# Result banks, fp32 tiles and order of the shared feed-forward in a kernel that joins a graph layer and a mixture of experts

## The chip, the cores and the metric

One core of a Trainium2 chip runs the whole program as one launch. The metric is device time of one execution in microseconds (us), lower is better. The engines are TensorE (PE in the profile; its weight loads are PEld), VectorE (DVE), ScalarE (ACT), GpSimd (POOL) and SyncE (SP, which issues transfers). Each runs its own list of instructions in order and waits for others at counters (semaphores). Products land in eight result banks of 128 x 512 fp32 values, which DVE and ACT read.

## The reference

Input x has 8 x 1024 tokens of width 128, adj is 1024 x 1024.

```python
x = x + gnn(layernorm(x), adj)          # two dense layers with batch norms
x = x + ffn(layernorm(x))

def ffn(x, Wr, W1s, b1s, W2s, b2s, W1p, b1p, W2p, b2p):      # F = 512, E = 8, K = 2
    shared = gelu(x @ W1s + b1s) @ W2s + b2s
    rw = softmax(x @ Wr)
    topw, topi = top_k(rw, K)
    topw = topw / sum(topw)
    mask = sum(one_hot(topi, E) * topw[..., None], axis=-2)
    h = gelu(einsum('bsd,edf->bsef', x, W1p) + b1p)
    priv = einsum('bsef,efd->bsed', h, W2p) + b2p
    return shared + einsum('bsed,bse->bsd', priv, mask)
```

## The kernel before, in words

The graph layer fills the first 204 us or so and isn't touched. Then the 8192 tokens are 16 tiles (t = 0 to 15, NT) of 512 tokens, four blocks of 128 each (BT), and two halves of eight tiles (HT). For each tile the program does three things.

- **Residual.** ACT applies the last batch norm (`affine`), PE turns the tile back to rows (`turn_back`, into bank t % 2), DVE adds it to x and takes the statistics (`x2_steps`); POOL computes the inverse roots for 16 blocks at a time (`row_roots`, L461). Ten tiles are done ahead (AHEAD); the other six stand between the halves.
- **Rows and choice.** DVE writes the normed rows (`rows_out`, L954), ACT their fp16 high part (`pay_high`, L627), DVE the low part (`pay_low`, L961). PE transposes both parts (`rows_t`, L1288, eight transposes into one bank, 5 or 6 by turns), ACT copies them out (`turned`, L632), PE forms the router's products (`logits`, into bank 7). After eight tiles DVE chooses the two experts (`choose`, from L990), ACT takes one exponential (`exponentials`, L636), PE forms ranks by products with triangular matrices (`ranks`, L1303, bank 6), DVE writes the weights (`weigh`, from L1011) and the places (`place`, from L1024).
- **Shared feed-forward.** PE: first product (`shared_up`, four chunks of three fp16 passes, L1190 to L1192; banks 2 and 3 for tiles 0 to 3, later 0 to 3). ACT: gelu. PE: second product, into a result bank. DVE: `shared_out` (L1083) adds it to the residual. The first WHOLE = 6 tiles are whole: the gelus are kept in fp32 (`gelus_whole`, L643) and the second product is fp32 (`whole_down`, four blocks at L1324 and L1326, always bank 4). The others are parted: ACT runs each gelu twice, fp32 and fp16 (`gelus_parted`, L653), DVE forms the low part (`shared_low`, L1078), PE multiplies in three fp16 passes (`parted_down`, banks 4 and 5 by turns). Parted tiles run in loops over pairs.

The orders are written out by hand, one for each engine. Behind the second half's place, DVE does tile 6's low parts and result, then the tables of the routed stage (`make_tables`) and a bias (`cut_bias`), then the next tiles. POOL sends the rows of all 64 blocks by one indirect transfer each (`dispatch`, L521), in the order of the blocks: those of tile t wait until `ffn_out` tells that shared_out(t) is done, and those of a half until `route_ready`; two `row_roots` stand among the first twelve. SP loads the tiles of the routed stage when all 64 have landed (`dispatched`). The routed stage (two phases of 39 tiles of 256 rows) follows and isn't touched.

Counters start with credit: `ffn_out`, `down_done` and `x2_done` with RING = 2, `gelu_done` and `lo_done` with FC = 4. So a wait for `ffn_out` of t + RING asks for shared_out(t - 1), and one of t + 1 for shared_out(t - 2).

## Time and profile before

| | |
|---|---|
| time, median of 3 runs | 655.79 us (655.79 to 656.97) |
| the profiled execution's own time | 656.68 us |
| its span, first to last instruction | 654.7 us |
| PE busy | 536.6 us, 82% of the span |
| DVE busy | 434.9 us, 66% |
| ACT busy | 348.5 us, 53% |
| POOL busy | 313.9 us, 48% |
| mean granted TensorE clock | 0.92 |

Times in rows count from the start of the span. The shares are means over stages with different limits; the stages that the change touches lie between 205 and 382 us, and there the starts, the idle time ahead of an instruction and what ended it tell more than the shares. Ends of matmuls are modelled, so that the start of the next one is the better mark. The granted clock is given in parts of full speed, 1.0 for 2.4 GHz and 0.5 for 1.2 GHz.

### The profile page before, as it was taken

The numbers are of one execution on the slowest core, as the hardware profiler recorded it, in microseconds if no ns is written. First come the engines' busy times: TensorE is split into PE (matmuls) and PEld (weight loads), VectorE is DVE, ScalarE is ACT, GpSimd is POOL, SyncE is SP. The second block draws the span as 40 slices with busy tenths as digits, with TensorE's granted clock in tenths as the row PEclk, the third lists the DMA queues.
The fourth block names the chain that finished last, engine by engine and source line by source line (L and its number), as shares of the span: only waits on it lengthen the run. The fifth ranks groups of instructions, "written<-read, shape, count | busy, mean of one in ns | idle before, by whom it ended". The sixth has DMA issues, their size and how long they took to land.

```text
span 654.7 us, 16865 instructions
## 1 busy us (share of the span) xinstructions
PE 536.6 (82%) x4899; PEld 388.4 (59%) x4899; DVE 434.9 (66%) x1057; ACT 348.5 (53%) x664; POOL 313.9 (48%) x284
## 2 busy tenths in 40 slices
PE   5939999997795596777879738999999399999991
PEld 3514344443333375565557627888888288898990
DVE  2977997544468969857866417677777077687780
ACT  4711132222674583374669526666676077676760
POOL 4435699100000302841356724677666436676774
PEclk9959999999797599898879959999999699999996
DMA  7940144803400000210193238999995156656630
GB/s 257 315 152 19 47 146 142 243 17 128 176 0 1 1 2 25 75 56 28 50 305 103 105 86 205 228 198 187 223 228 154 44 128 134 139 126 127 141 90 0
DMA packets 100339, 79.10 MB, mean 121 GB/s; under 512 B 49258, under 2 KB 90659, under 8 KB 100275
## 3 DMA queue, kind: packets, MB, share of 16 engines
q1 hardware_dynamic: 90962, 56.99, 34.3%
q0 software_dynamic: 9312, 21.26, 11.4%
q8 instruction: 39, 0.64, 0.4%
q14 instruction: 26, 0.20, 0.1%
HBM read 34.04 MB, written 36.72 MB: 108 GB/s over the span
## 4 chain that ended last, share of the span: by engine, by line
PE 52%; DVE 17%; issue 9%; DMA 6%; POOL 5%; ACT 5%; SPq 2%; ACTq 1%; POOLq 0%; DVEq 0%
PE bank L1191 13%; PE bank L1190 13%; PE bank L1192 12%; PE bank L1264 4%; PE bank L1234 3%; PE bank L1326 3%; DMA region<-first_rows 2%; POOL result L538 2%; POOL first_rows L521 2%; DVE st L777 1%; DVE region L758 1%; DMA second_rows<-store 1%; DVE st L915 1%; ACT region L698 1%; DVE store L820 1%
## 5 line engine op out<-in xcount | busy, mean ns | idle before, releaser
L1190 PE MATMUL bank<-region 128*128 (+3 forms) x1288 | 306.5, 261 | 45.7 <-DMA region<-first_rows 15.6
L1191 PE MATMUL bank<-region 128*128 (+3 forms) x1288 | 310.3, 262 | 0.1
L1192 PE MATMUL bank<-region 128*128 (+3 forms) x1288 | 309.4, 261 | 0.0
L698 ACT ACTIVATE region<-bank,vec 128x256 f32<-128x256 f32 x312 | 130.0, 471 | 102.7 <-PE bank L1192 72.8
L1190 PEld LDWEIGHTS bank<-region 128*128 128x128 f16 (+1 forms) x1288 | 127.9, 99 | 80.8 <-issue 53.3
L1136 DVE TENSOR_TENSOR region<-region 128x512 f16<-128x512 f32 x156 | 108.1, 693 | 86.4 <-ACT region L707 74.4
L1191 PEld LDWEIGHTS bank<-region 128*128 128x128 f16 (+1 forms) x1288 | 127.9, 99 | 29.8 <-issue 7.0
L1192 PEld LDWEIGHTS bank<-region 128*128 128x128 f16 (+1 forms) x1288 | 128.3, 100 | 28.7 <-issue 2.4
L529 POOL DMA_INDIRECT second_rows<-store x78 | 81.3, 1043 | 52.9 <-DVE store L1158 33.6
L538 POOL DMA_INDIRECT result<-store x78 | 81.5, 1046 | 49.2 <-DVE store L1158 26.7
L521 POOL DMA_INDIRECT first_rows<-store,idx x48 | 48.3, 1007 | 50.1 <-DVE store L1083 37.6
L582 ACT ACTIVATE region<-bank,vec 128x512 f32 (+1 forms) x32 | 21.9, 686 | 56.5 <-PE bank L1234 56.5
L653 ACT ACTIVATE region<-bank,vec 128x512 f32<-128x512 f32 x80 | 47.0, 721 | 7.1 <-DVE region L1078 7.0
L707 ACT ACTIVATE region<-region 128x512 f16<-128x512 f32 x78 | 49.4, 633 | 0.3 <-ACT region L698 0.2
L1158 DVE SCALAR_TENSOR_TENSOR store<-bank,store 128x128 f32<-128x128 f32 x156 | 47.0, 344 | 3.5 <-PE bank L1192 3.5
L461 POOL TENSOR_TENSOR rstd<-sm,mhalf 128x8 f32<-128x8 f32 (+1 forms) x12 | 25.0, 2092 | 44.7 <-DVE sm L772 44.7
L461 POOL TENSOR_TENSOR bna<-bnv,mhalf 128x2 f32<-128x2 f32 (+1 forms) x2 | 1.3, 640 | 84.4 <-DVE bnv L877 46.2
L1264 PE MATMUL bank<-store,w2t 128*128 128x512 f32 x64 | 31.9, 645 | 7.8 <-ACT store L608 7.0
L1078 DVE TENSOR_TENSOR region<-region 128x512 f16<-128x512 f32 x40 | 26.9, 688 | 15.5 <-ACT region L653 15.4
L1412 PE MATMUL bank<-region,ones 128*128 x156 | 34.3, 220 | 2.2 <-DVE store L1158 1.3
L521 POOL DMA_INDIRECT first_rows<-region,idx x16 | 16.3, 1022 | 38.6 <-DVE store L1035 34.2
L1147 DVE CAST region<-region 128x512 f16<-128x512 f32 x78 | 34.3, 440 | 0.0
(183 smaller groups left out, 701.8 us busy)
## 6 DMA issues: line engine op xcount, KB each, us to landing
store<-first_rows SPq DMA_DIRECT2D x39, 260.0 KB
store<-second_rows SPq DMA_DIRECT2D x39, 132.0 KB
weights_cut<-wprep SPq DMA_DIRECT2D x9, 512.0 KB, 3.1
region<-weights_cut SPq DMA_DIRECT2D x1, 4608.0 KB, 14.4
region<-in_adj SPq DMA_DIRECT2D x8, 512.0 KB, 7.6
store<-in_x SPq DMA_DIRECT2D x8, 512.0 KB, 7.8
first_rows<-trash SPq DMA_DIRECT2D x15, 260.0 KB
second_rows<-trash SPq DMA_DIRECT2D x15, 260.0 KB
```

Source lines behind the costliest of these rows:

```text
L521: pool.indirect_dma_start(xs, bass.IndirectOffsetOnAxis(idx[:, blk:blk + 1], 0), pay[blk // PB][:, blk % PB * RW:(blk % PB + 1) * RW], Non ...
L529: pool.indirect_dma_start(xs2, bass.IndirectOffsetOnAxis(row[:, AT:AT + 1].bitcast(i32), 0), row, None, bounds_check=E * RCAP - 1, oob_is_ ...
L538: pool.indirect_dma_start(out, bass.IndirectOffsetOnAxis(row[:, WHO - D:WHO - D + 1].bitcast(i32), 0), row[:, 0:D], None, bounds_check=TOK ...
L653: ins = nc.scalar.activation(o[:, c * T:(c + 1) * T], bank[c][:, :], ACT.Gelu, bias=vec[:, VEC["b1s"][0] + c:VEC["b1s"][0] + c + 1], scale ...
L698: nc.scalar.activation(h32[:, 2 * T * u + c * TR:2 * T * u + (c + 1) * TR], bank[2 * u + c // 2][:, c % 2 * TR:(c % 2 + 1) * TR], ACT.Gelu ...
L707: nc.scalar.activation(hb_hi[r % RING4][:, 0:2 * TR], h32[:, 2 * T * u:2 * T * u + 2 * TR], ACT.Copy).then_inc(hi_a, 1)
L1136: tt(hb_lo[r % RING4][:, w], h32[:, 2 * T * (r % 2) + w.start:2 * T * (r % 2) + w.stop], hb_hi[r % RING4][:, w], ALU.subtract).then_inc(lo ...
L1158: ins = stt(y, bank[4 + r % RING4][:, j * D:(j + 1) * D], row[:, j, weight:weight + 1], y, ALU.mult, ALU.add)
L1190: mm(o, lh, rh, start=start, stop=False)
L1191: mm(o, lh, rl, start=False, stop=False)
L1192: return mm(o, ll, rh, start=False, stop=stop)
L1264: ins = mm(bank[u][:, :], w2t[:, w], hr[u][:, g * T:(g + 1) * T], start=g == 0, stop=g == HG - 1)
```

## The change

Shared tiles use banks 4 and 5 by turns, whole ones too, and a whole tile's second product waits for the result of the tile before the last. The row transposes have bank 6 alone, so that each but the first waits until ACT has copied the one before it. Eight tiles are whole, and four pairs are parted. In both halves first products stand ahead of the wait for ranks on PE: tile 2's ahead of ranks(0), and those of tiles 6 and 7 ahead of ranks(1). shared_out(2) moves in between DVE's residual steps. Results 6 and 7 stand behind place(1) on DVE, ahead of tile 8's low parts, and the tables stand behind the result of tile 8 (WHOLE) instead of 6. ACT runs the gelus of tiles 6 and 7 ahead of the second exponential.

```diff
-WHOLE = 6
+WHOLE = 8
@@ ACT, turned(t)
-                nc.scalar.activation(both, bank[5 + t % 2][:, :].bitcast(f16).rearrange("p (s n) -> p s n", s=2), ACT.Copy).then_inc(xt_out, 1)
+                nc.scalar.activation(both, bank[6][:, :].bitcast(f16).rearrange("p (s n) -> p s n", s=2), ACT.Copy).then_inc(xt_out, 1)
@@ ACT, main order
             turned(NT - 1)
+            gelus_whole(6)
+            gelus_whole(7)
             exponentials(1)
             with act.Fori(WHOLE // 2, NT // 2) as i:
@@ DVE
-            def shared_out(b_, t):
+            def shared_out(t):
                 v.wait_ge(down_done, t + 1 + RING)
-                stt(residual(t), four(bank[b_][:, :]), 1.0 / WSCALE, residual(t), ALU.mult, ALU.add).then_inc(ffn_out, 1)
+                stt(residual(t), four(bank[4 + t % 2][:, :]), 1.0 / WSCALE, residual(t), ALU.mult, ALU.add).then_inc(ffn_out, 1)
@@ DVE, main order
-            x2_steps(AHEAD, NT)
-            shared_out(4, 2)
+            x2_steps(AHEAD, AHEAD + 3)
+            shared_out(2)
+            x2_steps(AHEAD + 3, NT)
             v.wait_ge(pool_pow, BATCH + 6)
             rows_out(HT)
...
             weigh(1)
             place(1)
+            shared_out(6)
+            shared_out(7)
             for c in range(FC):
                 shared_low(0, WHOLE, c)
             shared_step(0, WHOLE)
@@ PE, rows_t(t)
                 pe.wait_ge(pay_l, t + 1)
-                if t >= 2:
-                    pe.wait_ge(xt_out, t - 1)
-                o = bank[5 + t % 2][:, :].bitcast(f16)
+                if t:
+                    pe.wait_ge(xt_out, t)
+                o = bank[6][:, :].bitcast(f16)
@@ PE, whole_down(t)
                 if 0 in blocks:
                     pe.wait_ge(gelu_done, FC * (t + 2))
-                    pe.wait_ge(ffn_out, t + RING)
+                    pe.wait_ge(ffn_out, t + 1)
                 for j in blocks:
-                    o = bank[4][:, j * D:(j + 1) * D]
+                    o = bank[4 + t % 2][:, j * D:(j + 1) * D]
@@ PE, main order
             whole_down(1)
+            shared_up(2)
             ranks(0)
-            shared_up(2)
             turn_back(AHEAD + 2)
...
             whole_down(5, (2, 3))
+            shared_up(6)
+            shared_up(7)
+            ranks(1)
+            whole_down(6)
+            whole_down(7)
             shared_up(WHOLE)
-            ranks(1)
             shared_up(WHOLE + 1)
-            pe.wait_ge(ffn_out, WHOLE + RING)
             parted_down(0, WHOLE)
```

The order of instructions on PE at the row transposes of tiles 0 and 1, at the start of the first half: before, then now. The rows give the line, the operation, what is written from what, and the counters waited for; region1 holds the rows, bank 7 takes the router's products.

```order
L1288 MATMUL bank5<-region1 128x128 [waits pay_l,wall_loaded,wr_cut]
L1288 MATMUL bank5<-region1 128x128 x7
L1288 MATMUL bank6<-region1 128x128 [waits pay_l]
L1288 MATMUL bank6<-region1 128x128 x7
L1190 MATMUL bank7<-wr_hi,region2 128x8 [waits xt_out]
```

```order
L1293 MATMUL bank6<-region1 128x128 [waits pay_l,wall_loaded,wr_cut]
L1293 MATMUL bank6<-region1 128x128 x7
L1293 MATMUL bank6<-region1 128x128 [waits xt_out,pay_l]
L1293 MATMUL bank6<-region1 128x128 x7
L1195 MATMUL bank7<-wr_hi,region2 128x8 [waits xt_out]
```

Both tiles' transposes now go to bank 6, and tile 1's wait for the copy (`xt_out`) as well as for its rows.

The order on PE from ranks(1) on, behind the second half's rows: before, then now. The products of 128x512 are first products, those of 128x128 blocks of fp32 second products; region2 holds gelus and transposed rows, region1 weights.

```order
L1303 MATMUL bank6<-wprep,upto16 128x512 [waits oh_ready]
L1304 MATMUL bank6<-wprep,ones16 128x512
L1305 MATMUL bank7<-wprep,ones16 128x16
L1190 MATMUL bank0<-region2,region1 128x512 [waits gelu_done]
L1191 MATMUL bank0<-region2,region1 128x512
L1192 MATMUL bank0<-region2,region1 128x512
```

```order
L1308 MATMUL bank6<-wprep,upto16 128x512 [waits oh_ready]
L1309 MATMUL bank6<-wprep,ones16 128x512
L1310 MATMUL bank7<-wprep,ones16 128x16
L1329 MATMUL bank4<-gw1,ones16 128x128 [waits ffn_out,gelu_done]
L1331 MATMUL bank4<-region1,region2 128x128 x4
L1329 MATMUL bank4<-gw1,ones16 128x128
L1331 MATMUL bank4<-region1,region2 128x128 x4
L1329 MATMUL bank4<-gw1,ones16 128x128
L1331 MATMUL bank4<-region1,region2 128x128 x4
L1329 MATMUL bank4<-gw1,ones16 128x128
L1331 MATMUL bank4<-region1,region2 128x128 x4
L1329 MATMUL bank5<-gw1,ones16 128x128 [waits ffn_out,gelu_done]
```

Behind the ranks stood tile 7's first product; now the fp32 second products of tiles 6 (bank 4) and 7 (bank 5) stand there, and both first products ahead.

The order on ACT from the last copy of transposed rows to the second exponential: before, then now.

```order
L632 ACTIVATE region2<-bank6 128x2x512 [waits row_t]
L636 ACT_TABLE_LOAD
L636 ACTIVATE wprep<-wprep 128x32 [waits exp_in]
L684 UNCONDITIONAL_BRANCH
L684 ISA
```

```order
L632 ACTIVATE region2<-bank6 128x2x512 [waits row_t]
L643 ACTIVATE region2<-bank0,vec 128x512 [waits up_done,down_done]
L643 ACTIVATE region2<-bank1,vec 128x512 [waits up_done]
L643 ACTIVATE region2<-bank2,vec 128x512 [waits up_done]
L643 ACTIVATE region2<-bank3,vec 128x512 [waits up_done]
L643 ACTIVATE region2<-bank0,vec 128x512 [waits up_done,down_done]
L643 ACTIVATE region2<-bank1,vec 128x512 [waits up_done]
L643 ACTIVATE region2<-bank2,vec 128x512 [waits up_done]
L643 ACTIVATE region2<-bank3,vec 128x512 [waits up_done]
L636 ACT_TABLE_LOAD
L636 ACTIVATE wprep<-wprep 128x32 [waits exp_in]
```

Eight gelus now stand between the copy and the exponential's table load.

## Rows read from the trace of the kernel before

**Rows 1.** The chain that ended last: start, duration (us), engine, what, line.

```profile
225.86 1.03 PE bank L1288 x8
228.59 1.28 ACT L643
...
232.44 0.62 PE bank L1288 x8
...
269.01 0.69 DVE region L1083
...
366.80 1.16 POOL first_rows L521
...
380.92 2.56 DMA first_rows<-store,idx
```

**Rows 2.** Timeline, POOL: start, duration, line, operation, count, idle before and releaser.

```profile
355.82 1.16 POOL L521 DMA_INDIRECT first_rows<-store,idx  x1 [0.98 <-DVE store L1083]
```

**Rows 3.** Timeline, PE, row transposes of tile 1.

```profile
224.07 1.04 PE L1288 MATMUL bank<-region 128*128 128x128 f16 x8 [0.65 <-DVE region L961]
```

**Rows 4.** Timeline, ACT, copies of the transposed rows of tiles 0, 1, 3.

```profile
223.54 1.02 ACT L632 ACTIVATE region<-bank 128x1024 f16<-128x1024 f16 x1 [1.02 <-PE bank L1288]
...
225.23 1.02 ACT L632 ACTIVATE region<-bank 128x1024 f16<-128x1024 f16 x1
...
231.55 1.02 ACT L632 ACTIVATE region<-bank 128x1024 f16<-128x1024 f16 x1
```

**Rows 5.** Timeline, PE and DVE, ranks(0) and their reader.

```profile
251.96 0.39 PE L1303 MATMUL bank<-wprep,upto 128*128 128x512 f16 x1 [3.43 <-DVE wprep L1004]
...
253.48 0.69 DVE L1024 TENSOR_TENSOR wprep<-bank,vrows 128x512 f32<-128x512 f32 x1
```

**Rows 6.** Timeline, PE, blocks of fp32 second products (tile 2, then 3).

```profile
258.63 0.22 PE L1324 MATMUL bank<-gw,ones 128*128 128x128 f16 x1
...
259.63 0.22 PE L1324 MATMUL bank<-gw,ones 128*128 128x128 f16 x1
...
269.84 0.22 PE L1324 MATMUL bank<-gw,ones 128*128 128x128 f16 x1 [4.13 <-DVE region L1083]
```

**Rows 7.** Timeline, POOL, DVE and PE, middle of the second half's rows.

```profile
274.96 3.09 POOL L461 TENSOR_TENSOR rstd<-sm,mhalf 128x16 f32<-128x16 f32 x1
...
278.59 1.14 DVE L954 TENSOR_SCALAR wprep<-store,mean,rstd 128x128 f32<-128x128 f32 x4
...
281.44 0.62 PE L1288 MATMUL bank<-region,store 128*128 128x128 f16 x8 [1.28 <-DVE store L961]
...
282.78 0.23 PE L1324 MATMUL bank<-gw,ones 128*128 128x128 f16 x1 [0.44 <-ACT region L643]
```

**Rows 8.** Timeline, PE and DVE, from tile 5's second product to the weights.

```profile
294.40 0.23 PE L1324 MATMUL bank<-gw,ones 128*128 128x128 f16 x1 [0.44 <-ACT region L643]
...
296.23 0.31 PE L1324 MATMUL bank<-gw,ones 128*128 128x128 f16 x1
...
298.53 0.42 DVE L990 TENSOR_REDUCE wprep<-bank 128x32 f32<-128x256 f32 x1 [5.53 <-PE bank L1192]
...
306.86 0.39 PE L1303 MATMUL bank<-wprep,upto 128*128 128x512 f16 x1 [3.75 <-DVE wprep L1004]
...
307.30 0.18 DVE L1011 TENSOR_SCALAR wprep<-wprep 128x32 f32<-128x32 f32 x1
```

**Rows 9.** Timeline, DVE and ACT, tables, low parts and a pair's gelus.

```profile
319.06 0.17 DVE L1041 CAST vrows<-vrows 128x16 int32<-128x16 f32 x1
...
328.95 1.27 DVE L1078 TENSOR_TENSOR region<-region 128x512 f16<-128x512 f32 x2
...
338.50 9.35 ACT L653 ACTIVATE region<-bank,vec 128x512 f32<-128x512 f32 x16
```

**Rows 10.** Stretches: us, busy time of engines (instructions), PE clock, DMA share, GB/s.

```profile
294.40:298.30 3.90, 3.90 (x28) 3.83 (x29) 0.00 (x0) 2.14 (x2) 0.70 (x1) 0.56 0.21 73
308.00:311.00 3.00, 3.00 (x9) 1.14 (x8) 2.93 (x12) 1.32 (x3) 2.39 (x3) 0.53 0.25 89
```

More of the change, by code:

```diff
@@ L1130, in _ @@
             shared_step(0, NT - 2)
-            shared_out(5, NT - 1)
+            shared_out(NT - 1)
             def low(g, r, n):
```

10 lines of the change are left out of this document (5 added, 5 removed).

## The prediction, made before the changed kernel ran

> **What bounds the kernel now.** I read the chain of waits first. Its late part is a run of POOL's row transfers: from 366.80 to 380.92 twelve of them leave back to back, and then the last one lands [rows 1]. The loads of the routed stage wait for all 64 (the two waits on dispatched in the sync program), so what stands behind, some 273.8 us of the 654.7 us span, moves as a block, and the change doesn't touch it. The question is when the last transfer leaves. Next I read POOL alone: at 355.82 it had been idle 0.98 us and was released by the DVE line that adds a shared tile to the residual [rows 2]. From there to the next such start, 366.80 [rows 1], a pair of parted tiles takes 10.98 us. The end is thus set by the rate of the parted pairs and by when they start. That start I followed back: DVE's tables and bias from 319.06 to 328.95 [rows 9], the second half's choice at 298.53 [rows 8], and before it the stage of rows, where the same chain runs through TensorE's row transposes of tiles 2 and 4 and through the shared result at 269.01 [rows 1]. Everything below is a shift of one of these marks.
>
> **One bank for the row transposes (costs in the first half).** Before, tile 1's transposes began at 224.07, while ScalarE still read tile 0's bank: that copy runs from 223.54 for 1.02 us [rows 3, 4]. Now they wait for its end, 224.56, and some 0.06 of signal: 224.62, 0.55 late. Tile 1's copy began 1.16 after its transposes (225.23 against 224.07) [rows 3, 4], so now it begins at 225.78 and ends at 226.80; tile 2's transposes begin at 226.86 instead of 225.86 [rows 1], 1.00 late. The chain leads from these to tile 0's first products, the table load at 228.59, the gelus, the next rows and tile 4's transposes at 232.44 [rows 1], so the 1.00 is kept. At tile 4 the wait bites again: tile 3's copy, at 231.55 before [rows 4], ends at 233.57, and the transposes begin at 233.63, now 1.19 late. From there TensorE has work between the transposes; I allow 0.06 more at tile 7. The first half's choice, its ranks and POOL's first transfer come **1.25 later**. Bounds: 0.55 if tile 2's wait were absorbed, 2.5 if TensorE, whose transposes here run at half the later speed (1.04 in [rows 3], 0.62 at tile 4 in [rows 1]), kept the low clock for longer.
>
> The Trainium skill, PSUM — Partial Sum Buffer, section Summary: rules for kernel authors, says that where PSUM is read while a matmul runs, the matmul should target a different bank; that speaks against this part. It names no time. By it, taken to its end, the sum would be that of the second rival below; by the rows above, 1.25.
>
> **Products ahead of ranks(0) (nothing).** TensorE sat idle for 3.43 us before the ranks at 251.96 [rows 5]; now tile 2's four products stand there. The last two of them wait for gelus that themselves wait for a table load, so the ranks may start up to about 0.5 later than the shifted 253.2. DVE reads them only at 253.48 + 1.25 = 254.7 [rows 5], after the weights, 1.5 after the ranks' start, of which their three products fill little more than half a microsecond. Without that cover it would cost the 0.5. The products gain nothing: tile 2's second product waits for the transposed results, and these for DVE's place step.
>
> **Two result banks (gain in the second half, then cut).** TensorE sat idle for 4.13 us before tile 3's second product at 269.84, released by DVE's shared result of tile 2 [rows 6], on the chain at 269.01 [rows 1]. With banks 4 and 5 in turn it needs tile 1's result only, long done. It starts behind its gelus, about 267.3 with the 1.25, is over at about 271.3, and the row transposes of tile 8, which stood behind it, are no longer held. Moving shared_out(2) between the residual steps puts it into time in which DVE waited. By these alone the stage of rows would begin about 2.4 earlier. But **what is late next** is POOL: its root for tiles 12 to 15 stands behind twelve transfers and ends at 274.96 + 3.09 = 278.05 [rows 7], and these start 1.25 later. So the rows of tile 12 begin at 279.30 or a little after (278.59 before), take 1.1 [rows 7], and hold the low part of tile 11 behind them on DVE: 280.4, plus some 0.65 (1.27 for two such parts [rows 9]), and tile 11's transposes at 281.1 instead of 281.44 [rows 7]. The idle of 0.44 before 282.78, where TensorE waited for gelus [rows 7], is then gone (ScalarE is ahead): with the 0.34, tile 4's second product starts some 0.8 earlier, up to 0.9 by the overlap at the end of the small products in front of it; I take 0.85. TensorE is busy from there to tile 14, and one bank costs 0.18 at tile 15, which the wait for the gelus of tile 5 hides (0.44 again [rows 8]). Tile 5's product, 294.40 before [rows 8], starts at about 293.55. Its two blocks ran 1.83 each at the low clock (0.56 granted) [rows 8, 10], against 1.00 at the high one [rows 6]. If they run high, the second choice starts 0.85 + 2 x 0.83 = 2.5 earlier; if one of them does, 1.68; if none, 0.85. The trace doesn't tell which; I take the middle: **1.65 earlier**, 296.9 instead of 298.53.
>
> **Eight fp32 tiles.** Counted from the start of the second choice (0 = 298.53 before):
> - Before: tables start at 20.5, first low part behind them at 30.4 (319.06 and 328.95 [rows 9]).
> - Now TensorE fills its wait for the ranks, 3.75 before [rows 8], with eight products instead of four. The ranks start at 8.33 (306.86) and end half a microsecond later: 8.8. Two fp32 tiles follow, eight blocks of 1.00 [rows 6]: 16.8. Then the three passes of tile 8's first product and the signal, 0.75 (one such pass shows 0.39 with its tail [rows 5], so 0.4 to 1.2): 17.55. Table load, 1.28 [rows 1], which stands in front of every pair: 18.85. Sixteen gelus of tiles 8 and 9, 9.35 [rows 9]: 28.2. The last low part and the result of tile 8, 0.63 each by the two in [rows 9]: 29.5. Tables and bias, 9.89 as before: 39.4.
> - So the mark comes 9.0 later, and one pair fewer follows: 10.98 less [rows 1, 2]. **Net 2.0 earlier.**
>
> On DVE the two new results stand ahead of the low parts of tile 8; both are over by 17.6, and the first low part can't begin before 20, so they are covered. On ScalarE the exponential now stands behind eight gelus. Now it comes at about 9.4 (last product 7.0, gelu, then the table load that used to run while ScalarE waited), so DVE's weights, at 8.77 before (307.30 [rows 8]), start some 0.65 later, and so do place, the ranks' readers and POOL's second half. That costs nothing as long as place ends before the second fp32 tile, 16.8: it ends near 13.3, 3.5 to spare; and POOL then still has tiles 6 and 7 of the first half to send. Were the cover gone, the 0.65 would be the price. POOL itself: tiles 9 to 15 are seven times four transfers of 1.28 (366.80 to 380.92 is 11 steps [rows 1]), some 36 us from tile 9's result on, against 42 that the pairs allow. It isn't the bound, but a further whole tile would come near.
>
> **Sum.** -1.65 - 2.0 = -3.65 us. It is made on the profiled execution (656.68; span 654.7), which lies 0.89 above the median, 655.79; from the median: **652.1**.
>
> **Rivals.**
> - **The clock falls over the fp32 tiles (slower).** After the 3.75 idle before ranks(1), TensorE went on at the high clock for a moment and was granted 0.53 in 308 to 311 [rows 8, 10]. If that happens under tiles 6 and 7, each block costs 0.83 more, all eight 6.6, all on the chain: +3.0, 658.8. It beats the gain from the fifth block on (3.65 / 0.83 = 4.4). Against it: the idle shrinks to about 1.3, since eight products fill it, and TensorE is dense from there to 19. Two to five low blocks, or the fall elsewhere together with a first half that is 2.5 late, make the no-change case: about 655.5.
> - **One bank costs at every tile (slower).** If each of the seven waits of the first half showed the whole copy, 1.02 + 0.06, that is 7.6 instead of 1.25; POOL's root carries the other 6.3 into the second choice: +2.7, 658.5. Against it: at tiles 3, 5 and 6 the products between the transposes are longer than the copy, and the copies follow at some 2.6 a tile (231.55 - 223.54 for three) [rows 4], above the 1.8 to 2.2 that transposing and copying in turn take. This is the rule of the Trainium skill named above, taken to its end; the rows bear it out for tiles 1, 2 and 4 only.
> - **The second half gains nothing (less fast).** POOL's roots or a longer low clock in the first half eat all that the second bank gives: only the pair is left, -2.0, 653.8.
> - **The clock stays up (faster).** Tile 5's product runs high and the products around the tables, too, lose less to the low clock: -4.6 to -5.5, about 650.8.
>
> **How the numbers follow.** Chances: the forecast 0.55, less fast 0.10, clock stays up 0.10; no change 0.15; slower 0.10 (clock over the tiles 0.07, bank at every tile 0.03). A measurement of this kernel tells about 0.2%, 1.3 us, from no change, so faster 0.75, same 0.15, slower 0.10. The range leaves out the slower cases and the tails: from -5.8 (650.0) to -0.1 (655.7).
>
> **What would show it.** Right: idle time of some 0.5 before tile 1's and tile 2's transposes, released by ScalarE's copies; the first POOL transfer near 258.0 (1.25 late); no wait of tile 3's second product for DVE; the root's end near 279.3 with DVE's rows of tile 12 directly behind it; choice to tables 29.5 (20.5 before), then two tiles fewer; the last POOL issue near 377.3. Wrong: a granted clock near 0.5 during tiles 6 and 7; a choice to tables of more than 31; DVE or TensorE waiting for place; a first transfer later than 259.

## The result, and the profile after

The changed kernel took 652.66 us (median of 14 runs, 651.01 to 655.19) against 656.28 for the kernel before beside it (14 runs, 654.4 to 660.28): a ratio of 0.9948, 95% interval 0.9934 to 0.9962, about 3.6 us faster. The forecast was 652.1. Run a second time it gave 651.05 against 655.41, ratio 0.9924 (0.9898 to 0.9949); the recorded ratio is not the plain quotient of those medians, which is 0.9934, so the second gain is 4.4 us by the medians and 5.0 by the ratio. The profiled execution took 652.09 us with a span of 650.3. Line numbers after are up to 5 higher than before.

The chain that ended last, after (start, us, engine, what, line; compare [rows 1]):

```profile
272.24 1.59 POOL first_rows L521
274.13 1.44 POOL first_rows L521
275.58 2.95 POOL rstd L461
278.56 1.28 DVE wprep L956 x4
...
281.31 1.29 PE bank L1331 x8
282.71 1.81 PE bank L1331 x8
...
363.27 1.16 POOL first_rows L521
...
377.38 2.46 DMA first_rows<-store,idx
```

Before, the middle of this chain ran through TensorE and the shared result of tile 2; now it runs through POOL: transfers, then the root, then the rows of tile 12. That is the "late next" of the prediction. Two of the transfers took 1.59 and 1.44 us; in the trace of before the last ones ahead of the root took 0.96 to 1.04. The last one leaves at 377.38, forecast 377.3, against 380.92 [rows 1]. That near hit is partly luck: this execution reached its first row transposes 1.92 us earlier (220.49 against 222.41), in a stage that the change doesn't touch. Counted from there, the last transfer leaves 1.62 earlier than in the trace of before.

TensorE's timeline, after, at the row transposes of tiles 1, 2 and 4 (start, us, what, and in brackets the idle time ahead and what ended it):

```profile
222.80 1.01 PE L1293 MATMUL bank<-region 128*128 128x128 f16 x8 [1.29 <-ACT region L632]
225.10 1.01 PE L1293 MATMUL bank<-region 128*128 128x128 f16 x8 [0.99 <-ACT region L632]
...
231.93 0.61 PE L1293 MATMUL bank<-region,store 128*128 128x128 f16 x8 [0.22 <-ACT region L632]
```

All three wait for ScalarE's copy, 1.29, 0.99 and 0.22; at tile 1, [rows 3] had 0.65 of another wait.

TensorE after, from the first half's ranks to tile 3's second product (compare [rows 5, 6]); L1308 is the ranks, L1329 opens each fp32 block:

```profile
252.21 0.38 PE L1308 MATMUL bank<-wprep,upto 128*128 128x512 f16 x1
256.71 0.63 PE L1277 MATMUL bank<-ident_sb,region 128*128 128x128 f32 x4 [3.89 <-DVE store L912]
257.18 0.22 PE L1329 MATMUL bank<-gw,ones 128*128 128x128 f16 x1
258.46 0.31 PE L1329 MATMUL bank<-gw,ones 128*128 128x128 f16 x1
260.38 0.31 PE L1329 MATMUL bank<-gw,ones 128*128 128x128 f16 x1
...
267.24 0.23 PE L1329 MATMUL bank<-gw,ones 128*128 128x128 f16 x1 [0.34 <-ACT region L643]
268.26 0.22 PE L1329 MATMUL bank<-gw,ones 128*128 128x128 f16 x1
269.26 0.22 PE L1329 MATMUL bank<-gw,ones 128*128 128x128 f16 x1
```

The wait ahead of the ranks (3.43 in [rows 5]) is gone, and one of 3.89 stands behind them. Tile 2's blocks are then 1.28 and 1.92 apart instead of 1.00. Tile 3's product waits 0.34 for its gelus instead of 4.13 for DVE [rows 6], and its blocks are 1.00 apart.

Rows of tile 12 and tile 5's product after (DVE and TensorE; compare [rows 7, 8]):

```profile
278.56 1.28 DVE L956 TENSOR_SCALAR wprep<-store,mean,rstd 128x128 f32<-128x128 f32 x4 [1.45 <-POOL rstd L461]
...
280.33 0.62 PE L1293 MATMUL bank<-region,store 128*128 128x128 f16 x8 [2.26 <-DVE store L963]
...
294.33 0.23 PE L1329 MATMUL bank<-gw,ones 128*128 128x128 f16 x1 [0.18 <-ACT region L643]
295.34 0.22 PE L1329 MATMUL bank<-gw,ones 128*128 128x128 f16 x1
...
296.83 0.42 DVE L992 TENSOR_REDUCE wprep<-bank 128x32 f32<-128x256 f32 x1 [3.90 <-PE bank L1197]
```

From the second choice on (TensorE, DVE and POOL; compare [rows 2, 8, 9]):

```profile
305.19 0.39 PE L1308 MATMUL bank<-wprep,upto 128*128 128x512 f16 x1 [1.20 <-DVE wprep L1006]
306.30 0.18 DVE L1013 TENSOR_SCALAR wprep<-wprep 128x32 f32<-128x32 f32 x1 [0.57 <-ACT wprep L636]
...
326.50 0.17 DVE L1043 CAST vrows<-vrows 128x16 int32<-128x16 f32 x1
...
352.29 1.16 POOL L521 DMA_INDIRECT first_rows<-store,idx  x1 [2.17 <-DVE store L1085]
```

Stretches after: us, busy time of PE, PEld, DVE, ACT, POOL (instructions), then the granted clock, DMA share, GB/s (compare [rows 10]):

```profile
252.00:262.00 10.00, 6.11 (x38) 5.45 (x37) 8.96 (x39) 1.91 (x3) 4.77 (x5) 0.83 0.12 45
276.00:290.00 14.00, 11.74 (x131) 9.73 (x130) 8.41 (x23) 8.59 (x13) 7.55 (x6) 0.88 0.14 49
303.00:318.00 15.00, 13.02 (x95) 9.72 (x93) 8.53 (x23) 6.62 (x10) 9.26 (x10) 1.00 0.22 79
```

The clock is down around tile 2's and tile 4's products (0.83, 0.88) and at full speed under the new fp32 tiles 6 and 7.

### The profile page after: what moved, and what is told of

Read it like the earlier page. It is cut to its first block, busy times and chain, and to the rows that moved or that the text cites. A ratio compares the mean times of both kernels' runs of the same rounds, so it can differ in the third digit from the quotient of the medians.

```text
span 650.3 us, 16751 instructions
## 1 busy us (share of the span) xinstructions
PE 534.4 (82%) x4867; PEld 387.1 (60%) x4867; DVE 430.6 (66%) x1049; ACT 343.4 (53%) x655; POOL 315.3 (48%) x284
## 4 chain that ended last, share of the span: by engine, by line
PE 49%; DVE 16%; issue 11%; POOL 8%; ACT 7%; SPq 3%; DMA 3%; ACTq 1%; POOLq 0%; DVEq 0%
PE bank L1195 12%; PE bank L1196 12%; PE bank L1197 12%; POOL first_rows L521 4%; PE bank L1239 3%; PE bank L1269 3%; PE bank L1331 3%; POOL result L538 2%; DVE st L779 1%; ACT region L653 1%; DVE region L760 1%; ACT region L700 1%; DMA region<-first_rows 1%; POOL second_rows L529 1%; DVE store L822 1%
## 5 line engine op out<-in xcount | busy, mean ns | idle before, releaser
L1195 PE MATMUL bank<-region 128*128 (+3 forms) x1256 | 298.7, 261 | 47.3 <-DMA region<-first_rows 15.4
L1196 PE MATMUL bank<-region 128*128 (+3 forms) x1256 | 301.9, 261 | 0.1
L1197 PE MATMUL bank<-region 128*128 (+3 forms) x1256 | 301.0, 260 | 0.0
L1195 PEld LDWEIGHTS bank<-region 128*128 128x128 f16 (+1 forms) x1256 | 124.1, 99 | 82.7 <-issue 52.3
L1141 DVE TENSOR_TENSOR region<-region 128x512 f16<-128x512 f32 x156 | 108.0, 692 | 85.9 <-ACT region L709 72.3
L1196 PEld LDWEIGHTS bank<-region 128*128 128x128 f16 (+1 forms) x1256 | 124.2, 99 | 29.4 <-issue 6.2
L1197 PEld LDWEIGHTS bank<-region 128*128 128x128 f16 (+1 forms) x1256 | 124.6, 99 | 28.2 <-issue 1.6
L653 ACT ACTIVATE region<-bank,vec 128x512 f32<-128x512 f32 x64 | 37.6, 727 | 5.6 <-DVE region L1080 5.5
L521 POOL DMA_INDIRECT first_rows<-region,idx x16 | 18.1, 1128 | 40.1 <-DVE store L1037 35.7
L1331 PE MATMUL bank<-region 128*128 128x128 f32 x256 | 36.1, 297 | 0.0
L1331 PEld LDWEIGHTS bank<-region 128*128 128x128 f32 x256 | 33.7, 205 | 0.8
```

The lines of the kernel that those rows point to most:

```text
L521: pool.indirect_dma_start(xs, bass.IndirectOffsetOnAxis(idx[:, blk:blk + 1], 0), pay[blk // PB][:, blk % PB * RW:(blk % PB + 1) * RW], Non ...
L1141: tt(hb_lo[r % RING4][:, w], h32[:, 2 * T * (r % 2) + w.start:2 * T * (r % 2) + w.stop], hb_hi[r % RING4][:, w], ALU.subtract).then_inc(lo ...
L1195: mm(o, lh, rh, start=start, stop=False)
L1196: mm(o, lh, rl, start=False, stop=False)
L1197: return mm(o, ll, rh, start=False, stop=stop)
L1331: ins = mm(o, h_all[t % 2][:, c * T + j * P:c * T + (j + 1) * P], w2s[:, c * D:(c + 1) * D], start=False, stop=c == FC - 1)
```

## The experiments

What lies ahead of the first row transposes and behind the last transfer differs by 2 to 4 us between profiled executions, so I measured marks from the start of tile 0's row transposes on TensorE, each a difference of two starts (or of a start and an end) in one trace. "Tile 5's product" is the start of the first block of its fp32 second product on TensorE, which ends the work ahead of the second choice; "to choice" is the time from there to the second choice. "First low" is the first low part behind the bias. The marks of a row are from one profiled execution. Ratios are to the kernel before, run beside it.

| kernel | first choice | root's end | tile 5's product | to choice | second choice | second choice to first low | last transfer | ratio, 95% interval |
|---|---|---|---|---|---|---|---|---|
| before | 21.21 | 55.64 | 71.99 | 4.13 | 76.12 | 30.42 | 158.51 | |
| before_again | 21.21 | 58.41 | 75.61 | 4.06 | 79.67 | 29.24 | 161.59 | 0.9997 (0.9984 to 1.0010) |
| one_row_bank | 22.73 | 58.27 | 74.74 | 4.06 | 78.80 | 29.24 | 160.73 | 1.0033 (1.0018 to 1.0048) |
| six_tiles | 22.72 | 58.17 | 73.93 | 2.50 | 76.43 | 30.44 | 158.51 | 0.9983 (0.9970 to 0.9997) |
| changed | 22.74 | 58.03 | 73.84 | 2.50 | 76.34 | 39.32 | 156.89 | 0.9948 (0.9934 to 0.9962) |
| changed_again | 22.74 | 58.17 | 73.90 | 2.50 | 76.40 | 39.29 | 157.03 | 0.9924 (0.9898 to 0.9949) |
| root_early | 22.73 | 52.89 | 71.64 | 4.12 | 75.76 | 39.32 | 156.73 | 0.9957 (0.9941 to 0.9972) |
| first_half_two | 21.22 | 56.59 | 72.26 | 4.04 | 76.30 | 39.29 | 157.15 | 0.9957 (0.9942 to 0.9973) |
| ranks0_first | 22.74 | 57.58 | 71.74 | 4.14 | 75.88 | 39.28 | 156.79 | 0.9935 (0.9910 to 0.9960) |
| root_banks | 21.21 | 51.19 | 71.50 | 4.05 | 75.55 | 39.30 | 156.65 | 0.9929 (0.9907 to 0.9951) |
| banks_ranks | 21.21 | 56.82 | 70.99 | 4.07 | 75.06 | 39.32 | 156.14 | 0.9901 (0.9867 to 0.9936) |
| root_ranks | 22.73 | 52.36 | 71.10 | 3.57 | 74.67 | 39.30 | 154.59 | 0.9910 (0.9888 to 0.9932) |
| all_three | 21.22 | 51.59 | 70.34 | 2.50 | 72.84 | 39.31 | 153.55 | 0.9871 (0.9844 to 0.9899) |
| ten_tiles | 22.74 | 58.19 | 73.97 | 2.50 | 76.47 | 51.49 | 156.87 | 0.9960 (0.9942 to 0.9977) |

### The parts of the change

**one_row_bank**: the kernel before with one bank for the row transposes, and nothing else.

```diff
@@ PE, rows_t(t); ACT's copy reads bank[6]
-                if t >= 2:
-                    pe.wait_ge(xt_out, t - 1)
-                o = bank[5 + t % 2][:, :].bitcast(f16)
+                if t:
+                    pe.wait_ge(xt_out, t)
+                o = bank[6][:, :].bitcast(f16)
```

> The kernel before with one edit: the row transposes have bank 6 alone and wait for the copy of the tile before. Theory: the first half comes 1.25 to 1.5 us later, the second half's rows have no further loss (their pace is 2.6 us a tile, transposing and copying in turn take 1.8), and the end comes 1.2 to 1.5 later, about 657.6. Rivals: the idle time later takes the loss up, 656.3; or each tile pays the whole copy, 1.08 us at 14 tiles, 665 or more.

The first choice comes 1.52 later, and the kernel is slower by a ratio of 1.0033, some 2.2 us (1.2 to 3.1). This part alone is a loss, and the interval holds the 1.5 that the waits at tiles 1, 2 and 4 cost; the last transfer of its one trace lies between those of the two traces of before, so the price at the end rests on the times. The rival in which every tile pays (7.6) is out. The Trainium skill, PSUM — Partial Sum Buffer, section Summary: rules for kernel authors, tells authors to target another bank than the one that is being read while a matmul runs. This ratio agrees, with a price that the section doesn't give; here the wait comes from the program's own counter.

**six_tiles**: the changed kernel with six whole tiles, so the banks and the order without the fp32 pair.

```diff
-WHOLE = 8
+WHOLE = 6
@@ PE (gelus_whole and shared_out of tiles 6 and 7 taken out likewise)
-            shared_up(6)
-            shared_up(7)
-            ranks(1)
-            whole_down(6)
-            whole_down(7)
             shared_up(WHOLE)
+            ranks(1)
             shared_up(WHOLE + 1)
```

> The changed kernel with six fp32 tiles as before: two result banks, one bank for the rows and the products ahead of ranks(0) stay, tiles 6 and 7 are parted again and tile 7's products stand behind ranks(1). Theory of the prediction: the banks and the order bring 1.65 us and the fp32 pair 2.0, so about 654.6 where the kernel before has 656.3; tables 20.5 behind the second choice. Rival, which the two traces suggest (from tile 0's transposes to the second choice 76.1 before and 76.3 after): the banks bring nothing, the cost of the single bank and POOL's root eat them, and the fp32 pair is all; then 656.3 to 656.7.

Ratio 0.9983: the banks and the order gain about 1.1 us (0.2 to 2.0). To the changed kernel's 0.9948 are 0.0035 or 2.3 us, with the two intervals about 1.3 either way: the fp32 pair.

This kernel and one_row_bank, both timed against the same runs of the kernel before, differ in the two result banks, the place of shared_out(2) and that of tile 2's first product alone. From 1.0033 to 0.9983 are 3.3 us (1.9 to 4.6, with the two intervals; 2.6 by the medians). So the result banks and this order won about three, and one bank for the rows took some two of it back. TensorE at the start of tile 3's second product, in one_row_bank and then in six_tiles:

```profile
271.50 0.22 PE L1324 MATMUL bank<-gw,ones 128*128 128x128 f16 x1 [4.14 <-DVE region L1083]
```

```profile
269.18 0.23 PE L1325 MATMUL bank<-gw,ones 128*128 128x128 f16 x1 [0.34 <-ACT region L643]
```

The wait of 4.14 for DVE's shared result goes with the second result bank. In these two traces the second choice comes 2.37 earlier; 0.81 of that is won up to the start of tile 5's product, and 1.56 inside it, where the clock is high now. No run has the second result bank with tile 2's product and shared_out(2) in their old places.

**first_half_two**: banks 5 and 6 by turns in the first half, bank 6 alone in the second.

```diff
+        def rows_bank(t):
+            return 5 + t % 2 if t < HT else 6
@@ PE, rows_t(t); ACT's copy reads bank[rows_bank(t)]
-                if t:
-                    pe.wait_ge(xt_out, t)
-                o = bank[6][:, :].bitcast(f16)
+                if t >= 2:
+                    pe.wait_ge(xt_out, t - 1 if t < HT else t)
+                o = bank[rows_bank(t)][:, :].bitcast(f16)
```

> The changed kernel with the row transposes of the first half in banks 5 and 6 by turns again (tile 1's second product, the first in bank 5, comes behind them); the second half keeps bank 6 alone. Theory (one bank costs 1.25 to 1.5 us in the first half, and POOL's transfers and root carry it on): from tile 0's transposes to the first choice 21.2 us instead of 22.7, the first transfer and the root's end 1.5 earlier, the end 1.2 to 1.5 earlier than the changed kernel, about 651.3. Rival (the loss is absorbed before the end): first choice earlier, the last transfer and the end unchanged, 652.7.

The first choice is back at 21.22 and the root ends 1.44 earlier than in the changed kernel, but the second choice stays at 76.30, and the ratio is the changed kernel's within the intervals. What was won is lost at tile 5: its product starts 1.58 earlier than in the changed kernel, but its first two blocks start at 294.95 and 296.84, 1.89 apart, where the changed kernel has 1.01, and the choice comes 4.04 behind its start instead of 2.50.

**root_early**: POOL's root for tiles 12 to 15 behind eight transfers instead of twelve.

```diff
-                    if s == 0 and n in (BT - 1, 3 * BT - 1):
-                        row_roots(2 + n // (2 * BT))
+                    if s == 0 and n in (BT - 1, 2 * BT - 1):
+                        row_roots(2 + n // (2 * BT - 1))
```

> The changed kernel with one edit: POOL computes its root for tiles 12 to 15 behind eight row transfers instead of twelve. Theory (that root is what is late in the second half): DVE's wait of 1.45 us before the rows of tile 12, released by POOL, is gone, and the second choice, the last transfer and the end come 1.0 to 1.4 us earlier than in the changed kernel, about 651.4 where the changed kernel has 652.7. Rival (behind that wait something else is late anyway, TensorE's clock or the gelus): the wait is gone, but the second choice keeps its distance to the first choice, and the end stays within 0.4 of 652.7.

POOL, DVE and TensorE of root_early, root, rows of tile 12, transposes of tile 11 and tile 5's product:

```profile
271.31 3.00 POOL L461 TENSOR_TENSOR rstd<-sm,mhalf 128x16 f32<-128x16 f32 x1 [1.06 <-DVE sm L774]
...
278.14 1.20 DVE L956 TENSOR_SCALAR wprep<-store,mean,rstd 128x128 f32<-128x128 f32 x4
...
280.37 0.61 PE L1293 MATMUL bank<-region,store 128*128 128x128 f16 x8 [1.38 <-ACT region L632]
...
293.06 0.23 PE L1329 MATMUL bank<-gw,ones 128*128 128x128 f16 x1 [0.18 <-ACT region L643]
294.84 0.31 PE L1329 MATMUL bank<-gw,ones 128*128 128x128 f16 x1
```

The root now waits for DVE and ends 5.1 earlier, and DVE no longer waits for it. But tile 11's transposes now wait 1.38 for ScalarE's copy, the one bank again. Tile 5's product still starts 2.20 earlier than in the changed kernel. Its blocks are then 1.78 apart, the granted clock of 290 to 303 is 0.87, and 1.62 of the 2.20 is lost there. The second choice gains 0.58, and the time nothing that the intervals show.

**ranks0_first**: tile 2's first product behind the first half's ranks, as before the change.

```diff
-            shared_up(2)
             ranks(0)
+            shared_up(2)
```

> The changed kernel with tile 2's first product put back behind the first half's ranks. Theory (the product only moved TensorE's idle time, and the lower clock that followed it cost what was won, hidden behind POOL's root): the granted clock over the stretch of tile 2's second product is 0.95 or more instead of 0.83, its four blocks take 1.00 each instead of up to 1.92, and DVE's rows of tile 8 begin some 1.6 us earlier than in the changed kernel (48.2 after the first row transposes instead of 49.75). POOL's root stays the last to come, so that the second half's choice moves by less than 0.5 (76.3 after the first row transposes) and the time stays within 0.4 us of the changed kernel's, a ratio of 0.994 to 0.996. Rival (tile 2's product lies on the chain): the end follows by 1.6 us, ratio near 0.992.

TensorE in ranks0_first:

```profile
252.83 0.61 PE L1308 MATMUL bank<-wprep,upto 128*128 128x512 f16 x1 [3.44 <-DVE wprep L1006]
...
259.54 0.23 PE L1329 MATMUL bank<-gw,ones 128*128 128x128 f16 x1 [0.34 <-ACT region L643]
260.56 0.22 PE L1329 MATMUL bank<-gw,ones 128*128 128x128 f16 x1
...
293.49 0.23 PE L1329 MATMUL bank<-gw,ones 128*128 128x128 f16 x1 [0.18 <-ACT region L643]
295.32 0.31 PE L1329 MATMUL bank<-gw,ones 128*128 128x128 f16 x1
```

My reason was half wrong. The blocks do run 1.00 apart, but the low clock hasn't gone, it has moved ahead: the ranks and the first half of tile 2's first product now run at half speed (0.61 a pass against 0.38), and its second product starts 37.79 after the first row transposes instead of 36.69. DVE's rows of tile 8 come 49.25 after them instead of 49.75, so 0.5 and not 1.6 earlier. Tile 5's product starts 2.10 earlier than in the changed kernel, but its blocks are 1.83 apart, and all but 0.46 is lost again. The end follows no more than the theory said: 0.9935, inside the interval of the changed kernel.

**changed_again**: the changed kernel a second time.

> The changed kernel once more, beside the three others: a ratio of 0.9945 to 0.996, 22.7 from the first row transposes to the first choice, 29.6 from the second choice to the tables; where the low clock falls may differ from the first profile, and with it the second choice by up to 1 us.

All marks repeat within 0.15 us, low clock at tiles 2 and 4 included. The ratio, 0.9924, is a little better than I expected; its interval overlaps with the first one's.

### Why single edits gave nothing in the time

**all_three**: the root early, row transposes in two banks in both halves, and the ranks first, together.

```diff
+        def rows_bank(t):
+            return 5 + t % 2 if t < HT else 6 - (t >= HT + 2 and t % 2 == 0)
@@ PE, rows_t(t); ACT's copy reads bank[rows_bank(t)]
-                if t:
-                    pe.wait_ge(xt_out, t)
-                o = bank[6][:, :].bitcast(f16)
+                if t >= 2:
+                    pe.wait_ge(xt_out, t if t in (HT, HT + 1) else t - 1)
+                if t == HT + 2:
+                    pe.wait_ge(ffn_out, 4 + RING)
+                o = bank[rows_bank(t)][:, :].bitcast(f16)
@@ POOL and PE: as in root_early and ranks0_first
```

> The changed kernel with three edits at once: POOL's root for tiles 12 to 15 after eight transfers instead of twelve, the row transposes again in banks 5 and 6 by turns (in the second half bank 5 from tile 10 on, behind the shared result of tile 3), and tile 2's first product behind the first half's ranks. Theory (three things of like lateness stand side by side there, so that each edit alone gives nothing): first choice 21.2 after the first row transposes (22.7 in the changed kernel), second choice near 72.3 (76.3), the choice to the tables 29.6 as before, and the end some 3 to 4 us earlier than the changed kernel: ratio 0.988 to 0.990. Rival (whatever comes earlier there is given back to TensorE's clock): second choice at 75 or later, ratio 0.994 or more.

647.88 us against 655.41, ratio 0.9871: it beats both kernels, the changed one, timed beside it (651.05), by 3.2. The second choice comes at 72.84, 3.5 earlier than in the changed kernel, where the three alone gave 0.58, 0.46 and, in the first half only, 0.04. TensorE in all_three at tile 5's product, and the stretch around it, with a granted clock of 1.00 (0.87 in the same window of root_early, first_half_two and ranks0_first):

```profile
292.40 0.23 PE L1334 MATMUL bank<-gw,ones 128*128 128x128 f16 x1 [0.44 <-ACT region L646]
293.41 0.22 PE L1334 MATMUL bank<-gw,ones 128*128 128x128 f16 x1
```

```profile
290.00:303.00 13.00, 10.57 (x92) 7.35 (x92) 8.42 (x15) 8.59 (x14) 2.49 (x3) 1.00 0.10 35
```

Here the clock held at tile 5 (at tile 2 it had fallen: 0.66 in 252 to 262). The table tells more than my theory did. Up to the start of tile 5's product the single edits gave 2.20 (root), 1.58 (banks of the first half) and 2.10 (ranks), and the three together 3.50. So they overlap, as the theory says, but each gave something. The single edits lost 1.54 to 1.64 inside that one product, which ran at the low clock there and at the high one in the changed kernel. For each edit alone the rival, that TensorE's clock takes it back, was right; for the three together it was wrong. Why the clock falls there in one kernel and not in the other stays open: the same wait of 0.18 stands ahead of blocks 1.01 apart (changed) and 1.78 and 1.83 apart (root_early, ranks0_first).

Three more kernels leave one edit out each.

**root_banks** (ranks behind the product again):

```diff
+            shared_up(2)
             ranks(0)
-            shared_up(2)
```

> The kernel with the three edits, less one of them: tile 2's first product stands ahead of the first half's ranks again. Theory (all three are needed, since each leaves the others' lateness in place): tile 2's second product starts some 35 after the first row transposes, but a granted clock below 0.9 in the 10 us around it gives back 1.0 to 1.6, and the second choice comes 73.5 to 75 after the first row transposes (72.84 with all three, 76.3 to 76.4 in the changed kernel); ratio 0.988 to 0.992. Rival (the root and the banks alone do it): second choice at 72.8 or earlier, the time that of all three.

**banks_ranks** (root behind twelve transfers again):

```diff
-                    if s == 0 and n in (BT - 1, 2 * BT - 1):
-                        row_roots(2 + n // (2 * BT - 1))
+                    if s == 0 and n in (BT - 1, 3 * BT - 1):
+                        row_roots(2 + n // (2 * BT))
```

> The kernel with the three edits, less another: POOL's root for tiles 12 to 15 stands behind twelve transfers again. Theory (the root is the last to come again): the root ends 21.3 to 22.4 after the first transfer, some 56.5 after the first row transposes, DVE's rows of tile 12 follow directly, and the second choice comes 18.3 behind the root's end, near 74.9; some 2 us of the gain of the three is lost, ratio 0.990 to 0.993. Rival (the root is not on the chain): second choice at 73 or earlier.

**root_ranks** (one bank for all row transposes again):

```diff
@@ PE, rows_t(t); ACT's copy reads bank[6]
-                if t >= 2:
-                    pe.wait_ge(xt_out, t if t in (HT, HT + 1) else t - 1)
-                if t == HT + 2:
-                    pe.wait_ge(ffn_out, 4 + RING)
-                o = bank[rows_bank(t)][:, :].bitcast(f16)
+                if t:
+                    pe.wait_ge(xt_out, t)
+                o = bank[6][:, :].bitcast(f16)
```

> The kernel with the three edits, less the last: all row transposes in one bank. Theory (the wait for the copy at each tile is on the chain in both halves): first choice 22.7 after the first row transposes, second choice near 75.3 (75.76 with the root alone, 75.88 with the ranks alone), the end some 2.5 us later than with all three, ratio 0.991 to 0.994. Rival (one bank costs only the 1.5 of the first half): second choice near 74.3.

Second choices 75.55, 75.06 and 74.67: each edit left out costs 1.8 to 2.7 of the 3.5. The mark at tile 5's product parts this into chain and clock. Up to there the edits left out cost 1.16 (ranks), 0.65 (root) and 0.76 (banks). Inside the product they cost 1.55, 1.57 and 1.07: its first two blocks started 1.59 and 2.28 (root_banks), 1.61 and 2.28 (banks_ranks), 1.10 and 2.29 (root_ranks) before the next one, but 1.01 and 1.31 in all_three, and the granted clock in 290 to 303 was 0.87 in these three kernels and 1.00 in all_three. So by these profiles, one for each kernel, the larger part of what each edit is worth beside the others is the clock that came with it.

For the root, root's end at 56.82 plus 18.24 is what was worked out, but partly by chance: the 18.3 of the changed kernel has the low clock at tile 4 in it and none at tile 5, and here it is the other way round. For the bank it is 1.83, less than the theory's 2.5 and nearer to the rival, the first half's 1.5. The last transfers order the kernels as the second choices do (156.65, 156.14, 154.59, 153.55). Of the ratios (0.9929, 0.9901, 0.9910, 0.9871) only that of root_banks has an interval clear of all_three's; what the root or the banks are worth in time beside the other two edits is not shown.

### A further pair

**ten_tiles**: ten whole tiles.

```diff
-WHOLE = 8
+WHOLE = 10
@@ PE, behind ranks(1)
             whole_down(6)
+            shared_up(8)
             whole_down(7)
+            shared_up(9)
+            whole_down(8)
+            whole_down(9)
@@ ACT, behind exponentials(1); DVE: shared_out(8), shared_out(9) behind shared_out(7)
+            gelus_whole(8)
+            gelus_whole(9)
```

> The changed kernel with ten whole tiles instead of eight (their first and second products stand behind those of tiles 6 and 7 on TensorE, their gelus behind the second exponential, their results behind place). Theory (TensorE is full from the ranks on, so each whole tile costs its first product, some 2.6, and its four blocks of 1.00, 6.6 in all): the first low part behind the bias comes 13.2 later, 52.5 after the second choice instead of 39.3, and one pair of 10.98 fewer follows: 2.2 us later than the changed kernel, ratio near 0.998. Rival (each further pair gives 2 us again): ratio near 0.992.

ScalarE (second table load, gelus of the first pair) and POOL in ten_tiles:

```profile
311.80 1.28 ACT L643 ACT_TABLE_LOAD   x1 [4.30 <-PE bank L1201]
...
329.06 11.22 ACT L653 ACTIVATE region<-bank,vec 128x512 f32<-128x512 f32 x19 [8.07 <-PE bank L1201]
...
352.92 1.76 POOL L521 DMA_INDIRECT first_rows<-store,idx  x1 [7.90 <-DVE store L1087]
...
378.47 0.96 POOL L521 DMA_INDIRECT first_rows<-store,idx  x1 [0.30 <-issue]
```

The first low part comes 12.2 later than in changed_again, not 13.2: the table load that stood in front of the pair's gelus now stands at 311.80, beside TensorE's fp32 blocks (13.2 - 1.28 = 11.9, and the tables come 11.94 later). Twenty transfers then leave from 352.92 on with 0.30 between them: POOL is the bound, and no pair has room to gain. The last transfer, 156.87, is where it was, and the time, 652.65 against 651.05, is not better. Neither the 2.2 loss nor a further gain is shown by the trace.

### The kernel before once more

> The kernel before once more, for the spread of its stages. Theory (the stages between the first row transposes and the last transfer repeat, what lies ahead and behind varies by 1 to 2 us from one execution to the next): ratio 1.000 within its interval, 21.2 from the first row transposes to the first choice, 76 to the second, 158.5 to the last transfer, each within 0.5, and 272 to 274 from the last transfer to the end. Rival (the first trace of it was an exception): the second choice off by more than 1 us.

This is the kernel before without an edit, and the rival came true. TensorE in before_again (compare [rows 5, 6]): ranks(0), then tile 3's product.

```profile
252.06 0.61 PE L1303 MATMUL bank<-wprep,upto 128*128 128x512 f16 x1 [3.44 <-DVE wprep L1004]
...
272.67 0.27 PE L1324 MATMUL bank<-gw,ones 128*128 128x128 f16 x1 [4.13 <-DVE region L1083]
274.54 0.31 PE L1324 MATMUL bank<-gw,ones 128*128 128x128 f16 x1
276.45 0.32 PE L1324 MATMUL bank<-gw,ones 128*128 128x128 f16 x1
278.19 0.22 PE L1324 MATMUL bank<-gw,ones 128*128 128x128 f16 x1
```

And its stretches:

```profile
252.00:262.00 10.00, 9.10 (x33) 4.64 (x34) 8.11 (x32) 4.74 (x6) 4.13 (x4) 0.55 0.11 40
...
272.00:279.00 7.00, 6.33 (x35) 6.23 (x36) 6.04 (x19) 1.26 (x2) 5.26 (x5) 0.57 0.22 78
```

The same wait of 3.44 us ahead of the ranks was followed by the low clock here (0.61 for the first pass) and by the high one in [rows 5] (0.39). Tile 2's second product starts 37.55 after the first row transposes instead of 35.20, and tile 3's blocks are 1.87, 1.91 and 1.74 apart. The second choice comes 3.55 later than in the trace that I predicted from. In the stretch behind the choice it is the other way round: to the first low part 30.42 in the first trace, where the clock fell behind ranks(1) (0.53, [rows 10]), and 29.24 here. In the first trace, too, tile 3's blocks were slow behind the one at 269.84 [rows 6], which I had not read on to see:

```profile
271.05 0.32 PE L1324 MATMUL bank<-gw,ones 128*128 128x128 f16 x1
272.96 0.32 PE L1324 MATMUL bank<-gw,ones 128*128 128x128 f16 x1
274.48 0.22 PE L1324 MATMUL bank<-gw,ones 128*128 128x128 f16 x1
```

## Why the prediction was right, and where its steps were not

**The sum.** Forecast -3.65, measured -3.6 the first time and -4.4 the second (medians). Sign and size hold in the times. Between the first trace of before and that of the changed kernel the size holds less well: from the first row transposes to the last transfer the gain is 1.62, which is nearer to the rival in which the second half gains nothing (-2.0), and the way is that rival's, POOL's root and a low clock in front of the choice. What speaks against that rival are the timed ratio, whose interval is 2.5 to 4.3 us faster, the step from one_row_bank to six_tiles, and the second trace of before, against which the gain is 4.70. Of the faster rival the high clock at tile 5 came, but tile 4 lost what it won; the two slower ones did not come.

**One bank: 1.25 forecast, 1.53 measured.** The mechanism and the places were right; the rows above show the waits for ScalarE at tiles 1, 2 and 4. Counted from tile 0's, these transposes start 0.65, 1.16 and 1.41 later than before (forecast 0.55, 1.00, 1.19). The term was mis-sized by 0.28, within its bounds.

**Products ahead of ranks(0): "nothing" is near the net, but the step left the clock out.** I costed the moved wait at nothing and said the products gain nothing. In fact TensorE's wait moved behind the ranks and the clock fell under tile 2's fp32 blocks (1.28, 1.92 and 1.44 apart, 1.64 more than three at 1.00), while with the ranks first it fell under the ranks and the first product, which starts the blocks 1.1 later. By these two traces the net is 0.5 later at DVE's rows of tile 8, and POOL's root hid it.

**Two banks: -1.65 forecast; the trace alone would have called this step failed.** From the first row transposes, the second choice came 0.22 later than in the first trace of before, and 3.33 earlier than in the second. Timed, six_tiles gives -1.1 (-2.0 to -0.2) for the bank and order parts together, which holds the -1.65 (the 1.25 is in it); without the 1.25, the forecast of 2.90 stands against the 3.3 from one_row_bank to six_tiles. The removed wait and the timed size are so borne out, but the marks on the way were not met. Tile 5's product was to start 0.85 earlier; it started 1.85 later than in the trace predicted from (1.77 earlier than in the second). Two pieces make up the 2.70 in between. POOL's root ended 58.03 after the first row transposes where I had 56.9 (55.64 + 1.25), 0.28 of it the bank and 0.9 the longer transfers in front of it. And the low clock came to tile 4, whose first block took 1.30 and whose stretch of two blocks, transposes and the products behind these took 5.68 (281.09 to 286.77) instead of 4.06; the step had the clock there unchanged. Two others went the other way. Tile 3's product gained more than its wait: its blocks went from 1.21 and 1.91 apart to 1.00, which the root then hid. And the low clock, whose fate at tile 5 I had left in the middle, left tile 5 altogether (1.01 apart instead of 1.83), 0.83 better than the middle. That the second choice stood at 296.83, forecast 296.9, is luck: counted from the first row transposes it came 1.85 later than forecast, and all of this execution ran 1.9 earlier (220.49 against 222.41).

**The pair: -2.0 forecast.** Choice to tables 29.67 (29.5), to the first low part 39.32 (39.4), last transfer 41.23 behind it instead of 51.97, so 10.74 saved for 10.98, and -1.84 in all against the first trace. Against the second it is -1.37, and against six_tiles, from the second choice to the last transfer, -1.53 (82.08 to 80.55); -2.3 timed, give or take 1.3. The mechanism was right, the size was right or a little high. The exponential's delay came as worked out (weights 9.47 behind the choice, forecast 9.42, [0.57 <-ACT wprep]) and cost nothing, since TensorE's fp32 blocks ran on till 313.7. The remark that a further whole tile would come near POOL's bound fits ten_tiles, where two further ones make POOL the bound.

**The clock rival** (0.07): 1.00 in 303 to 318. The wait ahead of ranks(1) shrank to 1.20 (forecast 1.3), filled by eight products. The Trainium skill, TensorE: Matmul & The Clock Gate, section HAM oscillation — how this bites in real kernels, tells of a kernel that pays the slow clock anew behind each wait for its next piece of data, and advises a loop that keeps TensorE fed. The trace agrees under tiles 6 and 7, and at tile 3, where the wait of 4.13 and the slow blocks went together; it does not tell which of two equal waits is followed by the low clock, as the 3.43 and 3.44 ahead of ranks(0) show.

**The base.** The weakest part of the prediction was one that it didn't state: that one trace of before is the kernel before. Its second choice differs by 3.55 us between two executions, almost the whole forecast. The timed ratio of before_again, 0.9997, says that the runs as a group are the same; the trace I used lay at the quick end of the two in that stage.

## What to carry to other kernels

An edit that shows nothing in the time may have won something that was lost further on: here each of three won 1.6 to 2.2 up to one product and lost about 1.6 inside it to TensorE's clock. Follow the gain from mark to mark before calling an edit worthless, change together all that the trace names late next, then leave one out at a time. A wait of TensorE is not only its own length: look at the granted clock and the distance of the blocks behind it, and check where the wait has gone when a product is moved into it; here the low clock went with it. Before costing terms of 1 to 3 us from one trace, compare a second execution of the same kernel.

## What the runs showed of the hardware

- The granted clock after a wait is not a fixed property of a program: the same 3.43 to 3.44 us ahead of the same instruction left it at full speed once and at half speed another time (granted 1.00 and 0.55 in 252 to 262). In seven traces this wait was 3.43 to 3.45; the first pass behind it took 0.39 in three (before, banks_ranks, all_three) and 0.61 in four.
- A product's blocks of fp32 work were 1.00 apart at full clock and up to 1.92 at half, and at tile 5 the outcome repeated in both traces of the changed kernel (1.01).
- POOL's indirect transfers, mostly 0.96 to 1.04 us each with 0.30 between, took 1.44 to 1.59 at some places (272.24, 274.13, 281.41 and 283.16 in the changed kernel); with the root early (all_three) only the one at 283.10 did. What lengthens them was not tried and stays open.
- A table load on ScalarE took 1.28 us, and the next activation began 0.01 behind it (the second exponential in the changed kernel: load at 304.74, activation at 306.03). In ten_tiles, where the load ran beside TensorE's fp32 blocks and none stood in front of the first pair's gelus, the first low part came 1.0 earlier than worked out with it.
